# Scan of a state-space layer: which engine weighs the last of four chunks, and where its state lies

## What was changed

The scan of chunk 3 writes its state into the PSUM bank that holds its decay instead of into `E`. VectorE multiplies it from there with the row of C into `E` (`weigh_last`), GpSimd's weigh covers chunks 0 to 2 and waits for three scans, and a semaphore `last_done` is waited for by the decay that next writes that bank, by the load that overwrites the row, and by gather.

```diff
--- before.py
+++ after.py
@@ -465,11 +465,14 @@
         a_ps, b_ps, sil_done, blended, first_done, used, y_ps, add_done = (
             sem(n) for n in ("a_ps", "b_ps", "sil_done", "blended", "first_done", "used", "y_ps", "add_done"))
         dA_done, dbu_done, s_done, prod_done = (sem(n) for n in ("dA_done", "dbu_done", "s_done", "prod_done"))
+        last_done = sem("last_done")
         acc_done = [sem(f"acc_done{i}") for i in range(2)]
         stats, root, xn_done, tr, hT_first, hT_done = (sem(n) for n in ("stats", "root", "xn_done", "tr", "hT_first", "hT_done"))
         block = s.enter_context(nc.Block())
         NU = 6
         NJ = 8
+
+        NW = KC - 1
         STEPS = NB * NS
 
 
@@ -561,6 +564,7 @@
                     sp.wait_ge(dbu_done, drives_until(s, KC - 1))
                 else:
                     sp.wait_ge(prod_done, s + 1)
+                    sp.wait_ge(last_done, s + 1)
 
             def load_row(op):
                 s, drives = steps[op]
@@ -706,6 +710,8 @@
                 m, b, n = KC * s + c, s // NS, s % NS
                 if m >= 2:
                     act.wait_ge(s_done, m - 1)
+                if s and c == (NW + 2) % KC:
+                    act.wait_ge(last_done, s)
                 if n == 0:
                     act.wait_ge(ld_dtv[c], 16 * (b + 1))
                 act.activation(dA[m % 2][:, :], dtv[:, c, :], ACT.Exp, scale=negA[:, c, n:n + 1]).then_inc(dA_done, 1)
@@ -818,7 +824,14 @@
                 m = KC * s + c
                 v.wait_ge(dbu_done, drives_until(s, c))
                 v.wait_ge(dA_done, m + 1)
-                v.tensor_tensor_scan(E[:, s % NR, c, :], dA[m % 2][:, :], E[:, s % NR, c, :], 0.0, ALU.mult, ALU.add).then_inc(s_done, 1)
+                state = E[:, s % NR, c, :] if c < NW else dA[m % 2][:, :]
+                v.tensor_tensor_scan(state, dA[m % 2][:, :], E[:, s % NR, c, :], 0.0, ALU.mult, ALU.add).then_inc(s_done, 1)
+
+            def weigh_last(s):
+                op = weigh_op(s)
+                v.wait_ge(ld_bc[op % NBC], 16 * (op // NBC + 1))
+                v.wait_ge(s_done, KC * (s + 1))
+                v.tensor_tensor(E[:, s % NR, NW, :], dA[(KC * s + NW) % 2][:, :], BC[op % NBC][:, :], ALU.mult).then_inc(last_done, 1)
 
             def units(jj, pos, step):
                 if (jj, pos) in unit_job:
@@ -867,6 +880,7 @@
             for c in range(KC):
                 scan(0, c)
             mult(0, 0)
+            weigh_last(0)
             ln_sums(REST, 1)
             scan(1, 0)
             ln_scale(REST, 1)
@@ -876,7 +890,9 @@
                 turn_lo(t)
             scan(1, 2)
             scan(1, 3)
-            for t in range(8, NT):
+            turn_lo(8)
+            weigh_last(1)
+            for t in range(9, NT):
                 turn_lo(t)
             for jj in range(1, NB * NJ):
                 scan(2 * jj, 0)
@@ -885,6 +901,7 @@
                 scan(2 * jj, 2)
                 scan(2 * jj, 3)
                 mult(jj, 0)
+                weigh_last(2 * jj)
                 units(jj, 0, "blend")
                 add(jj - 1, 0)
                 scan(2 * jj + 1, 0)
@@ -896,6 +913,7 @@
                 units(jj, 1, "blend")
                 scan(2 * jj + 1, KC - 1)
                 units(jj, 1, "low")
+                weigh_last(2 * jj + 1)
             mult(NB * NJ - 1, 1)
             for t in range(LT):
                 add(NB * NJ - 1, t)
@@ -917,12 +935,13 @@
             def weigh(s):
                 op = weigh_op(s)
                 g.wait_ge(ld_bc[op % NBC], 16 * (op // NBC + 1))
-                g.wait_ge(s_done, KC * (s + 1))
-                g.tensor_tensor(E[:, s % NR, :, :], E[:, s % NR, :, :], spread(BC[op % NBC][:, :], KC), ALU.mult).then_inc(prod_done, 1)
+                g.wait_ge(s_done, KC * s + NW)
+                g.tensor_tensor(E[:, s % NR, 0:NW, :], E[:, s % NR, 0:NW, :], spread(BC[op % NBC][:, :], NW), ALU.mult).then_inc(prod_done, 1)
 
             def gather(s):
                 b, n = s // NS, s % NS
                 g.wait_ge(prod_done, s + 1)
+                g.wait_ge(last_done, s + 1)
                 if s >= 2:
                     g.wait_ge(acc_done[s % 2], 16 * (s // 2))
                 if n == 1:
```

## What the kernel has to compute

```python
def step(state, inp):
    d, b, c, u = inp
    dA = jnp.exp(d[..., None] * A)
    state = state * dA + (d * u)[..., None] * b[:, None, :]
    y = jnp.einsum('bdn,bn->bd', state, c)
    return (state, y)
```

```python
gate = jnp.einsum('bsh,ih->bsi', hidden_states, gate_w)
up = jnp.einsum('bsh,ih->bsi', hidden_states, up_w)
inter = jax.nn.silu(gate) * up
return jnp.einsum('bsi,hi->bsh', inter, down_w)
```

## Baseline

| | us |
|---|---|
| median of 3 runs | 1780.21 |
| lowest, highest | 1775.75, 1787.45 |
| profiled execution, its own time | 1778.58 |
| its span | 1776.8 |
| POOL busy in the span | 1172.6 (66%) |
| PE busy | 1522.9 (86%) |
| DVE busy | 1122.2 (63%) |
| ACT busy | 919.3 (52%) |

### Profiler output for the unedited kernel

One profiled execution on the slowest core, in us unless ns is written; L12 is line 12 of the kernel. 1 busy time (PEld: TensorE's weight loads), 2 busy tenths in 40 slices (PEclk: granted clock), 3 DMA queues, 4 the chain that ended last, 5 costly groups with the idle time before them and its releaser, 6 DMA issues. The chain is left out here.

```text
span 1776.8 us, 26446 instructions
## 1 busy us (share of the span) xinstructions
PE 1522.9 (86%) x6484; PEld 1091.2 (61%) x6485; DVE 1122.2 (63%) x2043; ACT 919.3 (52%) x1373; POOL 1172.6 (66%) x659
## 2 busy tenths in 40 slices
PE   4787875799999989999986374699999999999996
PEld 2343334576675656666654362588888888888885
DVE  4565555676776767677665749656565565665653
ACT  2355244675665656666653555445454444454442
POOL 2320224499999999999996023367766666676774
PEclk9787876799999999999998655699999999999998
DMA  6211224188978887887877631388888888888875
GB/s 234 98 46 53 96 89 125 54 172 169 200 179 184 162 210 182 171 200 168 182 155 156 225 123 62 91 191 195 195 200 191 194 191 203 180 192 198 192 136 102
DMA packets 102776, 281.87 MB, mean 159 GB/s; under 512 B 13729, under 2 KB 16194, under 8 KB 91458
## 3 DMA queue, kind: packets, MB, share of 16 engines
q0 software_dynamic: 43520, 155.57, 43.7%
q1 hardware_dynamic: 56578, 120.95, 22.8%
q10 hardware_dynamic: 2624, 4.72, 0.8%
HBM read 151.92 MB, written 133.46 MB: 161 GB/s over the span
## 5 line engine op out<-in xcount | busy, mean ns | idle before, releaser
L921 POOL TENSOR_TENSOR B_E<-B_E,B_BC 128x2048 f32<-128x2048 f32 x64 | 391.7, 6120 | 39.1 <-DVE B_E L821 39.0
L821 DVE TENSOR_TENSOR_SCAN B_E<-bank,B_E 128x512 f32<-128x512 f32 x256 | 305.6, 1213 | 144.4 <-POOL B_E L915 129.5
L915 POOL TENSOR_TENSOR B_E<-B_dtu,B_BC 128x512 f32<-128x512 f32 (+3 forms) x121 | 380.8, 3874 | 22.0 <-DMA B_BC<-bc_d 22.0
L1759 POOL DMA_INDIRECT out_x<-D_y,D_rows x144 | 259.5, 1802 | 86.8 <-issue 43.9
L711 ACT ACTIVATE bank<-B_dtv,negA 128x512 f32<-128x512 f32 x256 | 174.6, 690 | 203.4 <-DVE B_E L821 194.8
L637 PE MATMUL bank<-B_Wd,B_inter 128*128 128x512 f32 x512 | 236.2, 607 | 35.9 <-DVE X L815 34.5
L1724 POOL DMA_INDIRECT D_rows<-rows_d,D_source x144 | 153.9, 1069 | 119.6 <-issue 49.8
L1538 PE MATMUL bank<-W_gu_hi,D_xT_hi 128*128 x580 | 210.7, 363 | 1.0 <-ACT D_xT_hi L1597 0.9
L1539 PE MATMUL bank<-W_gu_lo,D_xT_hi 128*128 x580 | 196.3, 338 | 0.0
L637 PEld LDWEIGHTS bank<-B_Wd,B_inter 128*128 128x128 f32 x512 | 94.8, 192 | 156.5 <-issue 90.3
L1601 ACT ACTIVATE D_sil<-bank 128x192 f32<-128x192 f32 x145 | 48.0, 331 | 260.3 <-PE bank L1544 260.3
(11 more groups left out here) (281 smaller groups left out, 3407.5 us busy)
## 6 DMA issues: line engine op xcount, KB each, us to landing
y_d<-B_E POOLq DMA_DIRECT2D x64, 1024.0 KB, 11.4
B_BC<-bc_d SPq DMA_DIRECT2D x128, 256.0 KB, 5.1
W_raw_gu<-in_wgu SPq DMA_DIRECT2D x64, 384.0 KB, 4.6
W_raw_d<-in_wd SPq DMA_DIRECT2D x64, 256.0 KB, 3.8
rows_d<-C_row SPq DMA_DIRECT2D x4, 1090.0 KB, 4.9
X<-in_x SPq DMA_DIRECT2D x4, 1024.0 KB, 8.8
dt_d<-A_dtv SPq DMA_DIRECT2D x4, 1024.0 KB, 4.0
y_d<-A_du SPq DMA_DIRECT2D x4, 1024.0 KB, 6.0
```

The lines of the kernel that those rows point to most:

```text
L821: v.tensor_tensor_scan(E[:, s % NR, c, :], dA[m % 2][:, :], E[:, s % NR, c, :], 0.0, ALU.mult, ALU.add).then_inc(s_done, 1)
L915: g.tensor_tensor(E[:, s % NR, c:end, :], dtu[:, at:at + end - c, :], spread(BC[op % NBC][:, :], end - c), ALU.mult).then_inc(dbu_done, 1)
L921: g.tensor_tensor(E[:, s % NR, :, :], E[:, s % NR, :, :], spread(BC[op % NBC][:, :], KC), ALU.mult).then_inc(prod_done, 1)
L1759: g.indirect_dma_start(a["out"], bass.IndirectOffsetOnAxis(ap=rows[i][:, ROW - 1:ROW].bitcast(U32), axis=0), ysb[:, i, :], None, compute_o ...
```

## A guess before measuring

GpSimd was taken to pace the scan stage, with TensorE's idle time, some 50 us, limiting the gain; three quarters of it, 38 us, off 1780 gave 1742 us, range 1720 to 1774 us.

## Measured

Faster: a run takes 2.8% less time than it did.

The kernel took 1732.56 us (median of 4 runs, 1729.06 to 1737.0), against 1782.5 us for the kernel before in the same runs: a ratio of 0.9723, with a 95% interval from 0.9685 to 0.976. That is 49.9 us less. The profiled spans differ by 49.5 us (1776.8 and 1727.3).

The account below looks back on a forecast made before the run.

Parts of the forecast that it names:

- GpSimd sets the pace, and a quarter of weigh leaves it: Scan stage: GpSimd never pauses, about 9.8 us a step; weigh loses about 1.14 us a step, 73 us over 64 steps.
- The product fits on VectorE: Scan stage: one 128x512 product of 0.67 us per step takes VectorE to about 7.7 of 8.6 us, tightly.
- the wait of ScalarE's decay for the product: Scan stage: decay of chunk 1 waits for VectorE's product; the scan of chunk 0, 1.21 us, covers most of it.
- TensorE takes over, and three quarters of its idle time can be won: 38 us: Scan stage: TensorE catches up; some 50 us of 610 can be squeezed out, three quarters of it counted on, 38 us.
- waits for VectorE's adds: Scan stage: part of TensorE's idle time, waiting for adds in a fixed order, stays or grows with VectorE fuller.
- The rival of 1802 us: Scan stage: VectorE, carrying 43 us more, paces while accumulating stores stretch; half shows, 1802 us; slower by over 1%: 0.10.
- TensorE follows next: Scan stage: once weigh is shorter, TensorE, busy 45.21 and 46.61 us in 50, is what catches up.

## Afterwards

### Why the prediction was right, and which of its terms was too small

**Main cause.** Before the change GpSimd paced the scan stage: it was busy 499.29 of 500 us. The change made weigh (GpSimd's product with the row of C, 64 in all) about 1.1 us shorter (4.54 to 3.44 us from its start to the start of the next instruction). With nothing but that done (GpSimd weighs three chunks and nobody the fourth), the last accumulating store of the scan was issued at 915.8 us instead of 962.2, which is 46.4 of the 50.0 us that the change won there (912.2). Against that, taking a third of the gate and up matmuls away from TensorE in the kernel before moved that store by only 6.3 us. The time fell from 1782.5 to 1732.56 us, all of it up to that last store.

**GpSimd sets the pace, and a quarter of weigh leaves it.** Right. The estimate was 1.14 us a step, 73 us over 64 steps, as the most that could come; 1.10 us was measured. The stage was taken as too short, though: the prediction put 64 steps of about 9.8 us into 610 us, while they ran from the first weigh at 295.0 us to 962.2, with 10.1 us a step on average from 350 to 850 us. GpSimd's pace does not enter the forecast time, which goes by TensorE's idle time.

**The product fits on VectorE.** Right, at 0.67 us forecast and 0.68 us measured. VectorE went from 360 to 423 us busy in 500, and it had the time: it had waited 100.5 us in those 500 for GpSimd's drive (its product of dt*u with the row of B), and 5.5 after. With GpSimd weighing three chunks and nobody the fourth, so without the product, the stage ended no earlier (915.8 us). The prediction had most of the wait of ScalarE's decay for the product covered by a scan. ScalarE still waited 48.4 us in 500 for it, yet the kernel without product and held bank was no faster.

**What the prediction passed over.** It priced the product by an add that reads one operand from PSUM, and never asked what the same product costs with both in SBUF. There the price hangs on GpSimd: with the state left in `E`, the product took 3551 ns on average, up to 7235, and the kernel 1913.93 us, 167 us more than with the state in the bank (1746.55 us with the same masks in the experts' loop) and 7.4% more than the kernel before. So it is the state in the PSUM bank that makes the move to VectorE pay. The prediction did not argue this; that the add which it took as a price had the right kind of operands was luck. The Trainium skill, in "SBUF — State Buffer", section "Who interferes with whom", says that a VectorE instruction with two SBUF inputs contends with a GpSimd instruction that reads SBUF, and that one with at most one SBUF input does not. The Trainium skill, in the same page's section "Summary: rules for kernel authors", adds that the second to issue is blocked until the first finishes. By these rules the product from the bank must run at full speed beside weigh, and the one from `E` must wait. The traces agree: the product from the bank took 673 to 693 ns, and of the 64 products from `E` each of the 57 that took over 1 us ended 0.55 to 0.56 us after the end of a GpSimd weigh or drive. They differ in one point: 25 of these outlasted not only the GpSimd instruction that ran when they began, but the next as well, as the one of 6.20 us did.

**TensorE takes over, and three quarters of its idle time can be won: 38 us.** This is the term that was too small, and two errors in it partly cancel, which is luck. The stage gained 50.0 us.

- The idle time was read too large: about 4 us in 50 from two stretches, 50 us in all. From 350 to 850 us TensorE was idle for 29 of 500 us, 2.9 in 50, and for 36 us from 350 to 950. Another 20 us lay in the start of the stage, from 290 to 350 us, and stayed: TensorE was busy there for 40.33 of 60 us before and 39.42 after.
- The share was put too small: a quarter of it, waits for VectorE's adds, was to stay or grow. They vanished: TensorE's own wait at the down product for the adds was 26.3 us in those 500 us before and 0.3 after, and TensorE was idle 29 us before and 2.5 after. VectorE's adds were late because its scans waited for GpSimd, not because VectorE was full; with GpSimd weighing three chunks and nobody the fourth, this wait was 2.5 us.
- A term was missing: busy time shrank besides, from 273 ns a matmul (471.32 us by 1726) to 268 (497.53 by 1858). By time per matmul, idle included, 290 ns became 269, about three quarters of it idle time. Of the shorter busy time about half is the clock: the granted clock was 0.97 and 0.93 in two of the ten stretches of 50 us before, which makes 5 us of the 500, and 1.00 in all of them after. The rest is open.

1732.56 us lies within the range of 1720 to 1774 us, 9.4 us under the point of 1742.

**The rival of 1802 us,** in which VectorE becomes the pacing engine and the stores stretch, did not come. The median time from issue to landing of a store in that stage went from 11.4 to 10.6 us, with the DMA share up from 0.82 to 0.89.

**Where the other 20 us of the possible 70 stayed.** 64 steps of 1.10 us would be 70 us. After the change no single engine holds the rest. GpSimd relieved of another chunk: last store at 914.3 us. VectorE relieved of the product (in the kernel before, with weigh over three chunks): 915.8. TensorE relieved of a third of the gate and up matmuls: 914.9. None was earlier than the 912.2 us of after. GpSimd and TensorE relieved together: 897.0 us. So "TensorE follows next" was half the truth: GpSimd, busy 483 of 500 us, was still beside TensorE, busy 498. What holds the last of these at 897.0 us was read from its waits (VectorE in its order with ScalarE's decays) and not isolated; VectorE itself was busy for 427 of 500 us there.

### What to carry to other kernels

Work taken off an engine that never pauses while the others wait for it shortens the stage until the next one is full: here 50 of the 70 us taken off GpSimd. Count the next engine's idle time as winnable when it waits for an engine that itself waits for the pacer. Before work goes from GpSimd to VectorE beside a busy GpSimd, look where its operands lie: with one in PSUM it cost 0.68 us here, with both in SBUF 3.55 us on average. When relief of one engine shows nothing, relieve two at once before saying that neither limits.

### What was not expected of the hardware

A VectorE product with both operands in SBUF spent up to 7.2 us on work of 0.68 us, and its record counted the whole as busy: in the kernel after with chunk 3's state in `E`, VectorE looked busier (444.85 us in 500) than in the fast one (423.13), while it did a fifth fewer instructions (386 against 498). A long mean beside a short minimum in the row of a line (679 to 7235 ns for one shape) is the sign to look for. GpSimd paid as well: the 36 drives into which the end of such a product fell were longer than the others of their shape, 1741 ns against 1294 for 128x512.

Masking two register values a tile on TensorE's queue, and one on VectorE's, cost 14 us in the experts' loop of 144 tiles, about 0.1 us a tile. From the first gather of that loop to the end of the span it was 650.7 us in the kernel after and 665.2 us with the masks added, by these rows (min/median/max ns, first and last start) and the spans of 1727.3 and 1742.6 us:

```profile
L1747 POOL DMA_INDIRECT D_rows<-rows_d,idx_all x6: 946/956/1662, 1076.6 to 1083.7; - x6
```

```profile
L1747 POOL DMA_INDIRECT D_rows<-rows_d,idx_all x6: 946/956/1663, 1077.4 to 1084.4; - x6
```

With a third of the gate and up matmuls left out of the kernel after, TensorE's mean granted clock in the stage fell from 1.00 to 0.95 (from 0.99 to 0.94 in the kernel before): the engine had idle gaps of up to 5 us there, and time taken off it was partly paid back at the lower of its two levels (1.2 and 2.4 GHz).
